# Seven dummy products on TensorE ahead of the first scaling of a 30-step feed-forward loop

## The edit

TensorE's first five operations of the steps (the transposes of chunks 0, 1 and 2 and the products of chunks 0 and 1) are written out ahead of `run_scan`, in the order in which `run_scan` gave them before, and seven dummy products of 512 columns follow them. They multiply constants and write to a PSUM bank whose contents nobody reads. `DONE`, which tells `run_scan` the first step that it still has to do for each chunk, gets a table for each engine.

```diff
 DONE = {
-    "tanh": (1, 1, 1, 0), "u": (1, 1, 1, 0), "silu": (1, 1, 1, 0), "stats": (1, 1, 1, 0), "var": (1, 1, 1, 0),
-    "rstd": (1, 1, 1, 0), "turn": (0, 0, 0, 0), "silu_T": (0, 0, 0, 0), "product": (0, 0, 0, 0),
-    "scale": (0, 0, 0, 0), "bias": (0, 0, 0, 0),
+    "act": {"tanh": (1, 1, 1, 0), "silu": (1, 1, 1, 0), "silu_T": (0, 0, 0, 0), "scale": (0, 0, 0, 0)},
+    "dve": {"u": (1, 1, 1, 0), "stats": (1, 1, 1, 0), "var": (1, 1, 1, 0), "scale": (0, 0, 0, 0)},
+    "pe": {"turn": (1, 1, 1, 0), "product": (1, 1, 0, 0), "bias": (0, 0, 0, 0)},
+    "pool": {"var": (1, 1, 1, 0), "rstd": (1, 1, 1, 0)},
 }
...
-                    if DONE[name][c] <= step < N_ITERS + (name == "u"):
+                    if DONE[engine][name][c] <= step < N_ITERS + (name == "u"):
                         stages[name](c, step)
...
                 sum_masks(3, r, range(HALVES))
             for r in range(R):
                 times_weights(3, r)
+            step_turn(0, 0)
+            step_turn(1, 0)
+            step_product(0, 0)
+            step_product(1, 0)
+            step_turn(2, 0)
+            keep_clock(7)
             run_scan("pe", {"turn": step_turn, "product": step_product, "bias": step_bias})
```

## The computation

```python
x = x + gnn(_layernorm(x), adj, weight, bias)      # y = sum over r of (adj == r) @ x @ W_r, + bias
x = x + ffn(_layernorm(x), ln_w, ln_b, W, b)

def step(h, _):                                    # in ffn, scanned N_ITERS = 30 times
    h = h + 0.01 * jnp.tanh(h)
    h = h * jax.nn.sigmoid(h)
    h = _layernorm(h, ln_w, ln_b)
    h = jnp.einsum('bsc,dc->bsd', h, W) + b
    return (h, None)
```

## Baseline

| what | before |
|---|---|
| time, median of 3 runs | 163.09 us (162.86 to 166.91) |
| the profiled execution's own time | 162.68 us |
| its span, slowest core (core 6) | 160.8 us |
| spans of cores 0 to 7 | 159.7, 159.2, 160.0, 159.8, 160.0, 160.6, 160.8, 160.2 us |
| granted TensorE clock of cores 0 to 7 | 0.997, 1.000, 0.996, 1.000, 0.995, 0.989, 0.989, 1.000 |
| busy on core 6: PE, DVE, ACT, POOL | 139.5, 145.5, 138.4, 103.1 us |

### One profiled run, no edit

The page is one execution under the profiler, slowest core; times in us unless marked ns, Lnnn a source line. Parts: engine busy times, 40 slices in busy tenths (PEclk is TensorE's granted clock), DMA queues, the critical chain, the costliest instruction groups (busy, mean ns, idle before and its releaser), DMA issues.

```text
span 160.8 us, 3454 instructions; the slowest of 8 cores (159.2 to 160.8 us)
## 1 busy us (share of the span) xinstructions
PE 139.5 (87%) x1108; PEld 112.4 (70%) x1108; DVE 145.5 (90%) x505; ACT 138.4 (86%) x448; POOL 103.1 (64%) x193
## 2 busy tenths in 40 slices
PE   6999999779888888889888888888888899888881
PEld 2379899669766666667776777666667777767760
DVE  2789997687999999999999999999999999999993
ACT  3378234388999999999999999999999999999980
POOL 1303114636777777777788777777777777877771
PEclk9999999977999999999999999999999999999999
DMA  2993000000000000000000000000000000000003
GB/s 64 278 286 144 2 0 4 0 2 0 0 0 6 0 2 0 4 0 2 0 4 0 0 2 0 4 0 2 0 4 0 0 2 0 4 2 0 2 4 130
DMA packets 2709, 3.84 MB, mean 24 GB/s; under 512 B 385, under 2 KB 1538, under 8 KB 2690
## 3 DMA queue, kind: packets, MB, share of 16 engines
q1 hardware_dynamic: 2688, 3.61, 7.4%
q10 hardware_dynamic: 2, 0.00, 0.0%
HBM read 3.08 MB, written 0.52 MB: 22 GB/s over the span
## 4 chain that ended last, share of the span: by engine, by line
ACT 73%; PE 13%; DVE 4%; DMA 3%; POOL 2%; SPq 1%; issue 1%; POOLq 0%; DVEq 0%
ACT v L445 23%; ACT tanh_out L434 22%; ACT vT L450 19%; ACT psum L439 8%; PE psum L322 6%; DMA adj_in<-adj_t 3%; PE psum L332 3%; PE psum L357 2%; POOL rstd L268 1%; POOL rstd L281 1%; PE psum L347 1%; DVE u L632 1%; DVE h L561 1%; DVE stats L492 1%; DVE psum L645 1%
## 5 line engine op out<-in xcount | busy, mean ns | idle before, releaser
L281 POOL TENSOR_TENSOR rstd<-var,minus_half 128x2 f32<-128x2 f32 x120 | 84.0, 700 | 12.8 <-DVE var L651 5.5
L357 PE MATMUL psum<-w,vT 128*128 128x128 f32 x480 | 65.0, 279 | 0.3 <-ACT vT L450 0.3
L357 PEld LDWEIGHTS psum<-w,vT 128*128 128x128 f32 x480 | 60.1, 196 | 0.7 <-ACT vT L450 0.5
L632 DVE SCALAR_TENSOR_TENSOR u<-tanh_out,psum 128x256 f32<-128x256 f32 x116 | 47.8, 412 | 4.6 <-ACT tanh_out L434 0.7
L492 DVE BATCH_NORM_STATS2 stats<-v 128x6 f32<-128x256 f32 x120 | 50.7, 422 | 0.5 <-ACT v L445 0.5
L445 ACT ACTIVATE v<-u 128x256 f32<-128x256 f32 x120 | 49.5, 413 | 1.7 <-DVE u L632 1.7
L450 ACT ACTIVATE vT<-psum 128x256 f32<-128x256 f32 x120 | 44.8, 374 | 1.2 <-PE psum L347 1.1
L434 ACT ACTIVATE tanh_out<-psum 128x256 f32<-128x256 f32 x116 | 44.3, 382 | 0.3 <-PE psum L370 0.3
L645 DVE TENSOR_TENSOR psum<-psum,rstd 128x128 f32<-128x128 f32 x120 | 42.4, 354 | 0.3 <-POOL rstd L281 0.3
L347 PE MATMUL psum<-consts,u 128*128 128x128 f32 x240 | 42.6, 280 | 0.0
L373 PE MATMUL psum<-bias,ones 128*128 128x256 bf16 x60 | 17.1, 285 | 13.8 <-DVE psum L645 12.9
(11 more groups left out here) (47 smaller groups left out, 83.9 us busy)
## 6 DMA issues: line engine op xcount, KB each, us to landing
adj_in<-adj_t SPq DMA_DIRECT2D x8, 256.0 KB, 6.4
x<-x SPq DMA_DIRECT2D x4, 128.0 KB, 4.6
out<-x SPq DMA_DIRECT2D x4, 128.0 KB, 1.9
wg<-gnn_weight SPq DMA_DIRECT2D x1, 256.0 KB, 6.7
consts<-columns SPq DMA_DIRECT2D x1, 193.0 KB, 6.5
bias<-part SPq DMA_DIRECT2D x3, 0.2 KB, 1.7
ffn_bias<-rows ACTq DMA_DIRECT2D x1, 0.5 KB
```

Source lines behind the costliest of these rows:

```text
L281: nc.gpsimd.tensor_tensor(rstd[:, c], var[:, c], minus_half[:, 0:TPC], ALU.pow)\
L357: last = nc.tensor.matmul(h_ps[c][:, t, :], vT[:, c, t, :], w2[:, :], start=(own_banks or t == 0), stop=(own_banks or t == TPC - 1))
L632: nc.vector.scalar_tensor_tensor(out=u[:, c], in0=tanh_out[:, c], scalar=TANH_SHARE, in1=h0[:, c] if step == 0 else h_ps[c], op0=ALU.mult, ...
```

## Timing with the edit

The kernel needs nearly the same time, 0.4% less.

| what | before | after |
|---|---|---|
| time, median of 22 runs each | 163.06 us (162.57 to 167.30) | 162.13 us (161.57 to 165.06) |
| ratio to before | | 0.996, 95% interval 0.9942 to 0.9977 |
| profiled execution: time, span of the slowest core | 162.68 us, 160.8 us (core 6) | 163.03 us, 161.2 us (core 5) |

The ratio is worth 0.65 us (0.38 to 0.95) of 163.06 us; the two medians lie 0.93 us apart, within that interval. The stretch that the change touches can be read well, though. First the timeline of TensorE on core 6 after, which answers to the earlier trace rows: start us, duration us, engine, line and operation, idle time before and what ended it.

The account below looks back on a forecast made before the run. The slowest core sets the end, its steps running at ScalarE's pace. Without the clock fall core 6 goes from 160.8 to 159.8 us and core 7 ends at 160.2, so 163.1 us less 0.6 gives 162.5 us, range 161.9 to 163.2.

Parts of the forecast that it names:

- The hole and what fits into it: TensorE idle 1.71 us ahead of the first bias product; seven 512-column products take 1.5 us, leaving about 0.2 us to spare.
- The written-out order is the old one: TensorE's first five step operations, written out ahead of the loop, keep their old order; the change removes nothing.
- The filled hole prevents the fall: Behind the hole before the first bias product: once filled, no clock fall on cores 5 and 6, each about 1.0 us shorter.
- What a fall costs: First bias product to fourth step's two-tile bias product: 7.84 us on core 6, 6.83 on core 7; about 1.0 us lost.
- The time: Whole kernel: a gain of 0.6 us, from 163.1 to 162.5 us, range 161.9 to 163.2 us.
- The way to a longer time: Dummy products at half clock, 0.44 us each, 3.1 us in all, delay the first bias 1.4 us: 164.5 us.

## Review

### Why the prediction was right in its cause and off in its sizes

The main cause of the measured 0.996 is the clock: behind an idle stretch of 1.71 us, which TensorE had ahead of the first bias product, its granted clock fell to 0.50 on some cores, and with seven products in this hole no traced core fell there. 3 of 168 cores now show a fall anywhere (a mean clock below 0.99), against 81 of 264 in the kernel before; with the seven dummy products alone taken out again 23 of 88 fell and the ratio was 0.999. In the traces 5 of 16 cores fell behind the unfilled hole, and none of 24 with three, seven or fourteen products of 512 columns in it. As the time is that of the slowest of eight cores, one fallen core is enough, and before there was one in 32 of 33 executions, with the change in 3 of 21.

- **The hole and what fits into it.** The prediction read an idle stretch of 1.71 us on TensorE ahead of the first bias product, sized seven products at 1.5 us and expected about 0.2 us to spare. They took 1.67 us, of which 0.16 us lay under the end of the transposes ahead of them; 0.20 us of waiting stayed, and the first bias product came 2.10 us after the start of those transposes, as against 2.09 us before. Right.
- **The written-out order is the old one.** With the five operations written out ahead of the loop, but without the dummies, the ratio was 0.999 (0.9961 to 1.0018) and the falls were back, on 26% of the cores. Right: writing them out has no part in the gain that these runs show.
- **The filled hole prevents the fall.** Right. The prediction argued it from one execution, in which two cores fell and six with the same hole didn't, which was thin; the counts at the head of this section show it. The Trainium skill, "TensorE: Matmul & The Clock Gate", section "What's actually happening", says that a hardware block sets the share of clock pulses by how busy TensorE has been; the trace agrees, with 0.50, the 1.2 GHz level, behind the hole on some cores and 1.00, 2.4 GHz, behind the filled one.
- **What a fall costs.** The prediction had about 1.0 us on the core that falls, from 7.84 against 6.83 us over the first steps, not made up later. That it isn't made up is right: with the dummies taken out, a core that fell behind the hole and took 8.14 us over those steps, 1.3 us more than its undisturbed neighbours, took 124.92 us from its first to its last bias product, against about 123.6 us on theirs. The size was set too low as a general one: the three traced falls that began before 34 us cost 1.2 to 1.3 us, the two that began after it 1.0 us, and the prediction had only those two to go by.
- **The time.** Predicted was 163.1 - 0.6 = 162.5 us; measured were 162.13 us, within the range of 161.9 to 163.2. The 0.6 us was the distance in one execution between the slowest core, 160.8 us, and the slowest one without a fall, 160.2 us, and it was partly luck that this execution was close to the usual: over the executions counted, the slowest span has a median of 161.0 us before and 160.3 us with the change, a gain of 0.7 us, and the ratio gives 0.65 us. The median time fell by 0.93 us, half as much again as predicted, though 0.93 us lies within the interval of the ratio (0.38 to 0.95 us).
- **The way to a longer time** was that the products run at half the clock and hold up the first bias. The half clock was not seen: on all eight profiled cores the seven products took 1.67 us and the bias still waited 0.20 or 0.21 us. That a delay of the first bias would reach the end is right: with fourteen products it came 1.14 us late, and the spans grew by 1.1 us.

What stays open: four of the 22 executions with the change, none of them profiled, still have cores below 0.99, one core in three of them (spans 161.4 to 161.9 us) and three cores in the fourth, which took 165.06 us. Where these falls lie is not shown. In the traces with three and with fourteen dummy products the three cores that fell did so at 6 to 12 us, behind waits of 2.08, 2.12 and 3.06 us for the first masks, a second hole that the change doesn't touch; that it is the same here is likely. Why the hole of 1.71 us brings a fall on some cores and not on others stays open too.

### What to carry to other kernels

A short idle stretch of TensorE can cost time behind it too, by the slower clock (1.0 to 1.3 us here on a core that fell), and a fall that hit about 3 cores in 10 hit one of eight cores in nearly every execution (32 of 33): look at the granted clock of every core, not at the profiled one alone. Fill such a hole with products that need nothing and that nobody waits for, and size them by the hole: seven products of 512 columns in 1.71 us delayed nothing, fourteen held up the first bias by 1.14 us on every profiled core. Before and after are to be compared over many executions here, since a single profile can show a longer time for the faster kernel, as this one did (163.03 against 162.68 us).

### What the runs showed of the hardware that was not expected

- The same hole of 1.71 us, in the same program and with the same order of work, was followed by a fall on 5 of 16 profiled cores and by none on the rest; by the mean clocks 26 to 31% of all cores fell. On one core the clock was below 1.00 already between 32 and 33 us (0.91), while TensorE was idle; on another, whose bias product had ended the hole at 33.21 us, it was still 1.00 between 33 and 34 us and 0.74 in the next. Falls that began before 34 us cost 1.2 to 1.3 us, those after it 1.0 us.
- Waits of 2.08, 2.12 and 3.06 us for the first masks were followed by a fall on three profiled cores, one of 2.23 us on the slowest core of the profiled execution with the change by none.
- Seven products of 32 columns, which shorten the idle stretch by 0.16 us only, went with 11% of cores below 0.99 (9 of 80) instead of 26%. All nine had a mean clock of 0.984 or 0.985, while without dummies 10 of 23 stood near 0.989. Why the shallower ones vanished was not tried.
- Three products of 512 columns, with 1.07 us still idle, did as well as seven (ratios of 0.9961 and 0.996).
